# Perceiver attention on one core: the order of two VectorE operations, row maximum and copy of turned probabilities, is exchanged

**Trace summary.** How to read it: one execution, slowest core, us unless ns; L and a number is a source line. 1 busy time by engine, 2 the same in 40 slices (tenths; PEclk the granted TensorE clock), 3 DMA queues, 4 the chain that set the end, 5 groups by cost and what they waited for, 6 DMA issues and landing times. The chain is left out here.

```text
span 2368.3 us, 52231 instructions
## 1 busy us (share of the span) xinstructions
PE 2044.8 (86%) x15167; PEld 1519.4 (64%) x15167; DVE 1536.9 (65%) x3248; ACT 1307.5 (55%) x2474; POOL 606.6 (26%) x465
## 2 busy tenths in 40 slices
PE   5689798687788778998998999968977999969998
PEld 4567456577777765766766756755555666657776
DVE  5533675699999966656656656658878888851111
ACT  4233363255556547757757757725746888834332
POOL 2000110555555623323322422311123212100000
PEclk9789898699989989999999999988989999979999
DMA  3100000000000000000000000010000000000000
GB/s 119 69 1 0 1 0 1 1 1 0 0 0 0 0 1 1 1 2 1 1 2 2 0 2 2 1 72 1 0 0 2 1 0 0 1 1 1 0 0 18
DMA packets 8567, 18.21 MB, mean 8 GB/s; under 512 B 1307, under 2 KB 5855, under 8 KB 7647
## 3 DMA queue, kind: packets, MB, share of 16 engines
q1 hardware_dynamic: 8415, 16.34, 1.9%
HBM read 15.29 MB, written 1.05 MB: 7 GB/s over the span
## 5 line engine op out<-in xcount | busy, mean ns | idle before, releaser
L1420 PE MATMUL ps<-l1f_diagonal,l1f_chosen 128*128 128x128 f32 x2048 | 266.4, 293 | 87.5 <-DVE l1f_chosen L1539 87.5
L1420 PEld LDWEIGHTS ps<-l1f_diagonal,l1f_chosen 128*128 128x128 f32 x2048 | 257.1, 208 | 104.7 <-issue 88.4
L1539 DVE SCALAR_TENSOR_TENSOR l1f_chosen<-l1f_sums,l1f_top,l1f_chosen 128x1024 f32<-128x1024 f32 x128 | 269.6, 2146 | 3.7 <-issue 1.9
L1384 POOL TENSOR_TENSOR l1f_sums<-l1f_sim 128x2048 f32<-128x2048 f32 x64 | 239.0, 3736 | 120.2 <-DVE l1f_chosen L1539 114.3
L1993 DVE COPY l2x_probsT<-ps 128x384 f32<-128x384 f32 x256 | 142.8, 558 | 189.3 <-PE ps L1817 187.3
L1922 ACT ACTIVATE product_keys<-ps,l2x_neg_max 128x589 f32<-128x589 f32 x256 | 192.8, 753 | 110.5 <-DVE l2x_neg_max L1987 56.9
L1987 DVE TENSOR_REDUCE l2x_neg_max<-ps 128x1 f32<-128x589 f32 x256 | 194.6, 762 | 11.1 <-PE ps L1801 11.1
L682 PE MATMUL ps<-XNT,early_experts 128*128 x384 | 179.1, 603 | 13.9 <-PEq L674 13.9
L1817 PE MATMUL ps<-ident,product_keys 128*128 128x128 f32 (+1 forms) x1280 | 182.4, 273 | 6.0 <-DVE l2x_probsT L1993 3.4
L1726 POOL TENSOR_TENSOR l2x_q_low<-early_experts,l2x_q_high 64x512 fp32r<-64x512 f32 x128 | 162.8, 1272 | 86.2 <-ACT l2x_q_high L1896 71.2
L2335 DVE TENSOR_REDUCE l3f_neg_max<-ps 128x1 f32<-128x512 f32 x256 | 169.3, 684 | 8.8 <-PE ps L2242 5.7
(11 more groups left out here) (391 smaller groups left out, 3929.9 us busy)
## 6 DMA issues: line engine op xcount, KB each, us to landing
early_experts<-in_l0f_w SPq DMA_DIRECT2D x2, 1024.0 KB
early_experts<-in_l3f_w SPq DMA_DIRECT2D x1, 2048.0 KB, 7.6
product_keys<-in_l3f_w SPq DMA_DIRECT2D x1, 2048.0 KB, 12.0
product_keys<-in_l1f_wq SPq DMA_DIRECT2D x1, 1024.0 KB, 7.2
product_keys<-in_l1f_wqT SPq DMA_DIRECT2D x1, 1024.0 KB, 9.0
out<-X SPq DMA_DIRECT2D x1, 1024.0 KB, 5.1
w_l1f_downT<-in_l1f_downT SPq DMA_DIRECT2D x1, 512.0 KB, 10.0
w_l1f_up<-in_l1f_up SPq DMA_DIRECT2D x1, 512.0 KB, 10.8
```

The source lines that it names most:

```text
L1384: nc.gpsimd.tensor_tensor(sums[:, p].rearrange("p h (i j) -> p h i j", i=K), sim[:, slot, h:h + 2, :].unsqueeze(3).broadcast_to([P, 2, K, K]),
L1420: ins = nc.tensor.matmul(turned_banks(slot)[:, c * P:(c + 1) * P], chosen[:, p, h % 2, c * P:(c + 1) * P], diagonal[:, slot, h, :], start= ...
L1539: ins = nc.vector.scalar_tensor_tensor(out=chosen[:, p, h, :], in0=sums[:, p, h, :], scalar=top[:, slot, 2 * p + h, TOP - 1:TOP], in1=chos ...
```

**Starting point.**

| | us |
|---|---|
| median of 3 runs | 2373.75 |
| lowest and highest | 2369.89, 2380.32 |
| the profiled execution's own time | 2370.12 |
| its span | 2368.3 |
| TensorE busy (matmuls), whole span | 2044.8 (86%) |
| VectorE busy | 1536.9 (65%) |
| ScalarE busy | 1307.5 (55%) |
| copy of turned probabilities, VectorE, line 1993, 256 times | 142.8 busy |
| row maximum, VectorE, line 1987, 256 times | 194.6 busy |

**Computes.**

```python
def _L2_xattn_ref(image_embeds, latents, ln1_g, ln1_b, ln2_g, ln2_b, Wq, Wkv, Wo):
    x = layer_norm(image_embeds, ln1_g, ln1_b)      # context, 77 rows
    l = layer_norm(latents, ln2_g, ln2_b)           # 512 rows
    q = l @ Wq
    kv_in = jnp.concatenate([x, l], axis=1)
    k, v = jnp.split(kv_in @ Wkv, 2, axis=-1)
    q, k, v = (to_heads(q), to_heads(k), to_heads(v))
    scale = 1.0 / np.sqrt(np.sqrt(DIM_HEAD))
    w = jnp.einsum('bhqd,bhkd->bhqk', q * scale, k * scale)
    w = jax.nn.softmax(w.astype(jnp.float32), axis=-1).astype(q.dtype)
    out = jnp.einsum('bhqk,bhkd->bhqd', w, v)
    return out.transpose(0, 2, 1, 3).reshape(B, S_lat, INNER) @ Wo
# in reference():
x = x + jnp.tanh(g_xattn[2]) * _L2_xattn_ref(ctx_1024, _layernorm(x, axis=-1), ...)
```

**Change tried.** In VectorE's loop over the units the row maximum of unit u + 2 is issued ahead of the copy of unit u instead of behind it. The waits of both, their buffers, and the programs of all other engines stay as they are.

```diff
                     def body(turn, first, last):
                         for u in range(U):
+                            ahead(row_max, turn, u + 2, last)
                             copy_first(turn, u)
-                            ahead(row_max, turn, u + 2, last)
                             if u % PU == PU - 1:
                                 invert(turn, u // PU)
                             if u == PU + 4:
```

**Predicted.** It took TensorE to bound units with sums, and waits for VectorE's copy or the exponential those without. 20 us added and 6 us removed gave +14 us, so 2388 us, slower by 0.6%, range 2368 to 2404.

**Effect.** About level: a run takes 0.36% more time than it did.

| | before | after |
|---|---|---|
| median of 20 runs, us | 2372.26 | 2381.58 |
| lowest and highest, us | 2369.67, 2383.61 | 2376.85, 2388.33 |
| span of the profiled execution, us | 2368.3 | 2383.4 |
| first scores of the attention to the end of its last batch's operation at line 2025, us | 908.0 to 1570.6 | 915.4 to 1587.8 |

The ratio after to before is 1.0036, 95% interval 1.0026 to 1.0045: 9.3 us by the medians, slower by a little. The two profiled spans differ by more, 15.1 us. The attention stage holds 9.8 us of that (672.4 against 662.6); its start comes 7.4 us later in the profile after, out of stages that the change doesn't touch, and 2.1 us come back behind it. The executions of one kernel differ by up to 13.9 us (2369.67 to 2383.61 before), so the stage itself and the medians are what is compared.

What follows compares the result with a forecast made beforehand.

Steps and rivals of the forecast that it cites:

- What bounds the stage: Attention units: TensorE's own work sets 2.37 us with sums; without sums, waits for copy (1.36 us) or exponential (1.76 us).
- the prediction's step from 0.28 to 0.97 us: Units without sums: maximum starts 0.28 us after the turning, copy at about 0.97 instead of 0.66; next turning at 1.67.
- the sum: Attention units without sums, 64 of each kind: 20 us added, 6 us removed, total +14 us; units with sums hide the copy.
- 20 us on the units whose period had been set by the copy: Units without sums limited by VectorE's copy: period from 1.36 to 1.67 us, 64 x 0.31 = 20 us added.
- 6 us of gain on the other 64: Units without sums limited by the exponential: from 1.76 us to 1.67, limited by the copy, 64 x 0.09 = 6 us removed.
- 30.1 us of waiting for the exponential: TensorE's scores in the attention: the 30.1 us they waited for the exponential should go, since the maximum starts at once.
- The rival that the prediction named: Attention units: maximum over before turned probabilities are ready, copy not delayed, most of 30.1 us gained, about 2350 us; faster 0.15.

**Why the prediction was right in its direction and too high in its size.**

**What bounds the stage: right.** The attention runs in units of 128 queries of one head, and one unit's turning of probabilities (five transposes on TensorE) follows another. The prediction held that TensorE paces the units that also sum values, at 2.37 us, and that the units without sums wait: for VectorE's copy of turned probabilities in one, for the exponential in the other. The units with sums took 2.35 or 2.70 us on average, by what they sum, and hardly changed (2.35 and 2.73 after). Those without sums took 1.45 and 1.62 us on average, where TensorE's own work is about 1.1 (0.46 us from a turning to the next scores, 0.64 for these).

**The main cause of the outcome: the next turning waits for the copy of the present unit, and the new order puts the row maximum in front of that copy.** The scores two units ahead are issued just before the turning, so the maximum starts 0.27 us after the turning, not earlier, and the copy starts at 0.96 us instead of 0.66. The prediction had 0.28 and 0.97. The next turning came 1.65 us after the last in 112 of the 116 units without sums behind the first four of each batch; the prediction had 1.67. Every one of these turnings starts 0.145 to 0.147 us behind the end of the copy; before the change 28 of the 116 did, and the others came later behind it. TensorE's recorded wait for the copy grew from 3.4 to 34.0 us. That this is the cause was shown by changing it: with the old order put back in the units without sums alone the next turning came at 1.37 us again in the units without another limit and the kernel took 2360.57 us, 11.5 less than before the change (2372.09 in the same series); with the new order in those units alone it took 2386.56 us; with the new order everywhere but a maximum over half the keys (0.46 us instead of 0.77), behind which the copy starts 0.67 us after the turning, it took 2353.5 us, against 2358.52 us for the same short maximum in the old order.

**Two vector operations in a row overlap a little.** The copy starts 0.69 us after the maximum started, 0.08 us before the maximum's recorded end, and the prediction's step from 0.28 to 0.97 us is the same 0.69, though it gave 0.73 for a maximum (two in a row took 1.45). The Trainium skill, page "VectorE: DVE Perf Modes", section "The DRAIN you can't avoid", says that the next operation doesn't start until the pipe is empty, and adds that a following operation which isn't held back starts earlier. The trace agrees with that second part: 965.95 to 966.64 for a record of 0.77 us.

**The step that failed: the sum.** It put 20 us on the units whose period had been set by the copy, taking 64 of them at 1.36 us. Measured they gave 11.4 us: 56 lie behind the first four of each batch, and half of these also turn the inverse totals and had taken 1.53 us already, so they lost 0.14 us each and the other half 0.27. It put 6 us of gain on the other 64, taking one of 1.76 us for all. Measured that kind lost 1.7 us: before the change it averaged 1.62 us, and only units in which ScalarE also copies queries (of the 16 units of a turn u = 9, and u = 1 in a batch's last turn) reach 1.76. That the total of the two kinds, 13.1 us, lies near the predicted 14 is luck: a cost too high by 8.6 us and a gain that didn't come, 7.7 us, cancel.

**A term was missing.** In the first four units of a batch there is nothing to sum, so no unit hides the exponential; there the early maximum helps most. The four distances fell from 7.53 to 6.07 us together, 5.9 us over four batches. Of TensorE's 30.1 us of waiting for the exponential 9.5 lay there, 16.0 in the later units without sums, and 4.6 ahead of the first turnings of the four batches, where 4.6 were left after the change too. The prediction counted every batch as if all of it were in the steady pattern. A last small term, 1.6 us, lies in the units with sums: those that sum the last three chunks grew from 2.70 to 2.73 us, the others stayed at 2.35; no run looked for the cause. The account is then -5.9 + 1.7 + 11.4 + 1.6 = +8.8 us, and the medians differ by 9.3.

**The rival that the prediction named** was that the maximum would be over before the turned probabilities are ready, so that most of the 30.1 us of waiting for the exponential would be gained. The wait did go, to 6.1 us, but the maximum was not over in time. It nearly comes true when the maximum is short: with one of 0.46 us the kernel came to 2353.5 us, near the 2350 us that was given. A short maximum helps the old order too, though, to 2358.52 us, so that time is not the order's gain alone.

**What the largest new wait is worth: nothing.** After the change VectorE waits 182.7 us for scores, 162 times. The fastest kernel of the study (new order, short maximum) has 207.8 us of it, and the one with 92.4 us (new order in the units without sums alone) is the slowest. The Trainium skill, page "Perfetto Trace Analysis", section "Optimization Strategy", says to look for the gaps on the engine that matters and for what ends them. The traces agree. TensorE's recorded waits ahead of turnings for the copy and ahead of scores for the exponential, added up, are 14.1, 19.6, 23.6, 33.5, 40.1 and 42.6 us in the kernels of 2353.5, 2358.52, 2360.57, 2372.26, 2381.58 and 2386.56 us: the same order. VectorE's waits for scores are 207.8, 11.1, 16.7, 11.1, 182.7 and 92.4 us.

**What to carry to other kernels.**

When two operations on one in-order engine feed different consumers, write down for each when its input is ready and which start it gates, unit by unit through the pattern: here the best order differs between units, maximum first where TensorE has sums to hide the copy, copy first where it has none (2360.57 us against 2372.09 for copy first and 2381.58 for maximum first everywhere). Don't multiply the period of one unit by their number: average each position of the pattern over the trace, and count the beginning of each batch by itself.

**What the runs showed of the hardware.**

The releaser that the profile names can be wrong where two waits end close together. In the kernel before, 52.1 us ahead of the exponential are put down to TensorE's turning:

```profile
913.02 0.76 DVE L1987 TENSOR_REDUCE l2x_neg_max<-ps 128x1 f32<-128x589 f32 x1
...
914.00 0.75 ACT L1922 ACTIVATE product_keys<-ps,l2x_neg_max 128x589 f32<-128x589 f32 x1 [0.90 <-PE ps L1817]
```

The exponential starts 0.22 us behind the maximum's end at 913.78. The same 0.22 us are found in 92 of the 96 waits that are put down to the turning, and in all 108 where the maximum is named. After the change all idle time ahead of the exponentials is 7.9 us, which fits the maximum as the cause of both.

A maximum of 589 values out of PSUM took 0.76 us and one of 294 took 0.46: by these two sizes, an estimate of 1.0 ns for each value and about 0.17 us besides.
